# A Mamba-2 layer with an MLP behind it: the scan output built channel-major, decay rows spread by DMA

## The edit

In the first phase the scan output is built with channels in the partitions. For each chunk and half of the heads, TensorE multiplies the state (64 columns of one head as weights) with C scaled by the decay, and x with the masked decay matrix, both into the same PSUM region; the even head of a pair writes partitions 0 to 63 and the odd one 64 to 127. The cumulative decays and their exponentials are stored to HBM and loaded again, spread over 128 partitions, by DMA. GpSimd masks the decay matrices (`affine_select`), scales C, the state and x; the logarithm of dt goes into the bias of the exponential, which is now one ScalarE instruction per head and chunk. The skip product is made by ScalarE, z is projected channel-major and its SiLU is read from PSUM. In the second phase y is loaded channel-major, there are no transposes of it, and the mean square is formed by ScalarE squares, three GpSimd additions and a matmul with ones behind the output projection.

```diff
+                def store_decays(u):
+                    if u.exists():
+                        wait(sp, acs_ready, u, 1)
+                        sp.dma_start(acs[u.b].rearrange("k c h t -> h k c t"), acsT[:, :, :, :]
+                                     ).then_inc(acs_stored.sem, 16)
+                        wait(sp, acs_stored, u, 16)
+                def spread_decays(u, c, g):
+                    if u.exists():
+                        wait(sp, y_ps, u.back(1), c * G2 + g + 1)
+                        heads = slice(g * GH, (g + 1) * GH)
+                        for k, (dst, loaded) in enumerate(((e, e_loaded), (cx, cx_loaded))):
+                            row = acs[u.b, k, c, heads, :].rearrange("h t -> (h t)")
+                            sp.dma_start(dst[:, c, g].rearrange("p h t -> p (h t)"),
+                                         row.partition_broadcast(P)).then_inc(loaded[c][g].sem, 16)
...
+                def scale_inputs(u, c):
+                    if c == 0:
+                        wait(pool, x_tok_ready, u, PAIRS)
+                        wait(pool, ecum_ready, u, 1)
+                    wait(pool, st_ps, u.back(1), c * G2 + G2)
+                    pool.tensor_tensor(heads(xdd[:, c, :]), heads(x_tok[:, c, :]),
+                                       per_head(ecum[:, u.b, 0, c, :]), ALU.mult
+                                       ).then_inc(xdd_ready.sem, 1)
+                def keep_causal(u, c):
+                    if not u.exists():
+                        return
+                    for g in range(G2):
+                        wait(pool, e_loaded[c][g], u, 16)
+                    wait(pool, paced, u, c)
+                    pool.tensor_tensor(pace_pool[:, :], power_t[:, 0:1], power_t[:, 0:1], ALU.add
+                                       ).then_inc(paced.sem, 1)
+                    for g in range(G2):
+                        pool.affine_select(e[:, c, g], e[:, c, g], [[0, GH], [1, P]], ALU.is_ge, masked,
+                                           base=0, channel_multiplier=-1).then_inc(e_causal.sem, 1)
+                def scale_c(u, c, g):
+                    if not u.exists():
+                        return
+                    wait(pool, xc_ready, u, PAIRS)
+                    wait(pool, cx_loaded[c][g], u, 16)
+                    pool.tensor_tensor(cx[:, c, g], cx[:, c, g],
+                                       bcT[:, u.b, 1, chunk(c)].unsqueeze(1).to_broadcast([P, GH, P]),
+                                       ALU.mult).then_inc(cx_ready.sem, 1)
+                def decay_state(u, c):
+                    wait(pool, y_ps, u, c * G2 + G2)
+                    wait(pool, st_added, u, c * G2)
+                    pool.tensor_tensor(heads(state[:, u.b, :]), heads(state[:, u.b, :]),
+                                       per_head(ecum[:, u.b, 1, c, :]), ALU.mult
+                                       ).then_inc(st_decayed.sem, 1)
                 def step(u):
-                    for c in range(CH):
...
-                            ALU.mult).then_inc(xd_ready.sem, 1)
+                    n = u.ahead(1)
+                    scale_inputs(u, 0)
+                    keep_causal(u, 1)
+                    for g in range(G2):
+                        scale_c(u, 1, g)
+                    decay_state(u, 0)
+                    scale_inputs(u, 1)
+                    if n.exists():
+                        ln_root(n.ahead(1))
...
+                    keep_causal(n, 0)
+                    decay_state(u, 1)
+                    for g in range(G2):
+                        scale_c(n, 0, g)
...
+                def outputs(u, c, g):
+                    wait(pe, y_added, u if c else u.back(1), (1 - c) * G2 + g + 1 if not c else g + 1)
                     if c == 0:
-                        wait(pe, xc_ready, u, PAIRS)
...
-                              ).then_inc(off_ps.sem, 1)
+                        wait(pe, st_added, u.back(2), CH * G2)
+                    else:
+                        wait(pe, st_added, u, G2)
+                    wait(pe, x_tok_ready, u, PAIRS)
+                    wait(pe, cx_ready, u, c * G2 + g + 1)
+                    wait(pe, s_ready, u, c * G2 + g + 1)
+                    for p in range(GH // 2):
+                        halves = [(h, 2 * p + h, ps_y[g][h * HD:(h + 1) * HD, chunk(p)]) for h in range(2)]
+                        for h, head, out in halves:
+                            o = (g * GH + head) * HD
+                            pe.matmul(out, state[:, u.b, o:o + HD], cx[:, c, g, head, :],
+                                      start=True, stop=False)
+                        for h, head, out in halves:
+                            o = (g * GH + head) * HD
+                            ins = pe.matmul(out, x_tok[:, c, o:o + HD], e[:, c, g, head, :],
+                                            start=False, stop=True)
+                    ins.then_inc(y_ps.sem, 1)
...
+                    if more:
+                        project_dt(n)
+                        project_x(n, 0)
+                        transpose_dt(n)
+                        project_x(n, 1)
+                    outputs(u, 0, 0)
+                    if more:
+                        project_x(n, 2)
+                    outputs(u, 0, 1)
+                    if more:
+                        cumulate(n)
+                    for g in range(G2):
+                        new_state(u, 0, g)
+                    if more:
+                        project_x(n, 3)
+                        project_x(n, 4)
+                        project_z(n, 0)
+                    outputs(u, 1, 0)
+                    if more:
+                        project_z(n, 1)
+                    outputs(u, 1, 1)
+                    if more:
+                        project_z(n, 2)
+                        transpose_xn(n.ahead(1), 0)
+                        project_z(n, 3)
+                        for i in range(PAIRS - 1):
                             transpose_x(n, i)
+                    for g in range(G2):
+                        new_state(u, 1, g)
+                    if more:
+                        transpose_x(n, PAIRS - 1)
+                        transpose_xn(n.ahead(1), 1)
+                    c_dot_b(n)
...
+                def skip(u, g):
+                    wait(act, xT_ps, u, 2 * g + 2)
+                    for m in range(4 * g, 4 * g + 4):
+                        ins = act.activation(acc[:, u.b, m, :], acc[:, u.b, m, :], ACT.Copy,
+                                             scale=d_ch[:, m:m + 1])
+                    ins.then_inc(skip_ready.sem, 1)
...
                def decay_exp(u, c, g):
...
+                    for h in range(GH):
+                        head = g * GH + h
+                        ins = act.activation(e[:, c, g, h, :], e[:, c, g, h, :], ACT.Exp,
+                                             bias=bias_e[:, u.b, c, head:head + 1])
+                    ins.then_inc(e_ready.sem, 1)
...
+                    decay_exp(u, 0, 0)
                     if more:
                         raw_copy(n, 0)
                     decay_exp(u, 0, 1)
                     if more:
+                        softplus(n)
                         raw_copy(n, 1)
+                        log_dt(n)
                         raw_copy(n, 2)
+                        exp_cum(n)
+                    decay_exp(u, 1, 0)
                     if more:
                         raw_copy(n, 3)
+                    decay_exp(u, 1, 1)
+                    if more:
+                        raw_copy(n, 4)
                         silu_x(n, 0)
                         silu_x(n, 1)
+                        silu_z(n, 0)
                         silu_x(n, 2)
                         silu_x(n, 3)
+                        silu_z(n, 1)
                         silu_x(n, 4)
+                        silu_z(n, 2)
+                        silu_z(n, 3)
                         xn_high(n.ahead(1), 0)
                         x_tok_copy(n, 0)
                         x_tok_copy(n, 1)
                         x_tok_copy(n, 2)
                         x_tok_copy(n, 3)
+                        xn_high(n.ahead(1), 1)
                         x_tok_copy(n, 4)
+                        skip(n, 0)
+                        skip(n, 1)
...
+                def mask(u, c, g):
+                    wait(dve, e_ready, u, c * G2 + g + 1)
+                    if c == 0 and g == 0:
+                        wait(dve, cb_ps, u, 1)
+                    dve.tensor_tensor(e[:, c, g], e[:, c, g],
+                                      ps_c[:, chunk(c)].unsqueeze(1).to_broadcast([P, GH, P]), ALU.mult
                                       ).then_inc(s_ready.sem, 1)
...
+                def add_y(u, c, g):
+                    k = c * G2 + g + 1
+                    wait(dve, y_ps, u, k)
+                    wait(dve, skip_ready, u, g + 1)
+                    y = acc[:, u.b, 4 * g:4 * g + 4, chunk(c)]
```

(129 more changed lines are left out.)

643 lines of the change are left out of this document (223 added, 420 removed).

## The computation

```python
z, xBC, dt_raw = split(layernorm(x) @ in_proj_w.T)          # 1024, 1280, 16
xBC = silu(conv_b + causal_conv4(xBC)); x, Bm, Cm = split(xBC)
dt = softplus(dt_raw + dt_bias); A_cs = cumsum(dt * A, within the chunk)
Lmat = where(causal, exp(A_cs[i] - A_cs[j]), 0)
y = einsum((Cm @ Bm.T)[i, j] * Lmat * dt[j], x)             # within the chunk
y = y + einsum(Cm, state before the chunk) * exp(A_cs)
state = state * exp(A_cs[-1]) + einsum(dt * exp(A_cs[-1] - A_cs), Bm, x)
y = (y + x * D) * silu(z)
y = y * rsqrt(mean(y * y) + eps) * norm_w
x1 = u + y @ out_proj_w.T
out = x1 + square(relu(ternary_fc(ln(x1)) + gate * low_rank(ln(x1)))) @ ternary_proj
```

## The kernel as it stood

| | measured |
|---|---|
| median of 3 runs | 3221.95 us |
| span of the profiled execution | 3218.4 us |
| TensorE busy | 3125.1 us (97%) |
| VectorE busy | 2251.5 us (70%) |
| ScalarE busy | 1703.1 us (53%) |
| GpSimd busy | 256.5 us (8%) |
| DMA | 134.27 MB, q1 11.6% of 16 engines |
| moved, y to HBM and back | 64 times 512 KB, 32 times 1024 KB |
| from 100 to 1600 us, L530 (`intra`), TensorE | 1952 instructions, mean 271 ns |
| same stretch, L508 (`off_diagonal`) | 244, mean 618 ns |
| same stretch, L496 (`broadcast`) | 488, mean 314 ns |
| from 1760 to 3100 us, L1394 (`transpose_y`) | 460, mean 272 ns |

### Profiler output for the unedited kernel

The page is one execution under the profiler, slowest core; times in us unless marked ns, Lnnn a source line. Parts: engine busy times, 40 slices in busy tenths (PEclk is TensorE's granted clock), DMA queues, the critical chain, the costliest instruction groups (busy, mean ns, idle before and its releaser), DMA issues. The chain is left out here.

```text
span 3218.4 us, 55416 instructions
## 1 busy us (share of the span) xinstructions
PE 3125.1 (97%) x19320; PEld 2670.9 (83%) x19320; DVE 2251.5 (70%) x4300; ACT 1703.1 (53%) x3515; POOL 256.5 (8%) x260
## 2 busy tenths in 40 slices
PE   5999999999999999999967999999999999999999
PEld 5888888888888888888736888898888889888888
DVE  5898889888889888898866545554554555555454
ACT  4777777777777777777752322332333233233323
POOL 0111011011011110110100000000000000000000
PEclk9999999999999999999988999999999999999999
DMA  2010010010010100100041110111011011101100
GB/s 81 22 39 32 28 40 26 33 40 27 33 39 20 40 27 33 40 26 33 27 147 53 53 53 29 49 52 45 33 52 52 29 49 52 52 30 49 52 29 24
DMA packets 53585, 134.27 MB, mean 42 GB/s; under 512 B 8000, under 2 KB 8384, under 8 KB 52432
## 3 DMA queue, kind: packets, MB, share of 16 engines
q1 hardware_dynamic: 53472, 133.10, 11.6%
HBM read 82.75 MB, written 50.33 MB: 41 GB/s over the span
## 5 line engine op out<-in xcount | busy, mean ns | idle before, releaser
L1432 PE MATMUL q<-x2T_hi,fc 128*128 128x256 f32 x2048 | 519.2, 287 | 1.7 <-DVE zl L1594 1.0
L1433 PE MATMUL q<-x2T_lo,fc 128*128 128x256 f32 x2048 | 507.7, 281 | 0.0
L1444 PE MATMUL q<-proj,r_hi 128*128 128x512 f32 x1024 | 407.1, 398 | 0.0
L1444 PE MATMUL q<-proj,r_lo 128*128 128x512 f32 x1024 | 404.9, 395 | 0.0
L884 DVE SCALAR_TENSOR_TENSOR acc<-raw,cw,acc 128x256 f32<-128x256 f32 x960 | 393.3, 478 | 10.6 <-ACT acc L656 8.1
L109 PE MATMUL ps_x<-xnT_hi,w_hi 128*128 128x256 f32 x1280 | 392.7, 307 | 1.4 <-DVE xnT_lo L825 1.4
L1432 PEld LDWEIGHTS q<-x2T_hi,fc 128*128 128x128 f32 x2048 | 387.9, 189 | 2.4 <-DVE zl L1594 1.4
L1433 PEld LDWEIGHTS q<-x2T_lo,fc 128*128 128x128 f32 x2048 | 388.3, 190 | 0.0
L109 PE MATMUL ps_x<-xnT_hi,w_lo 128*128 128x256 f32 x1280 | 360.1, 281 | 0.0
L109 PE MATMUL ps_x<-xnT_lo,w_hi 128*128 128x256 f32 x1280 | 359.8, 281 | 0.0
L1490 ACT ACTIVATE x2T_hi<-q 128x512 fp32r<-128x512 f32 x64 | 34.9, 596 | 565.1 <-PE q L1413 565.1
(11 more groups left out here) (180 smaller groups left out, 6553.7 us busy)
## 6 DMA issues: line engine op xcount, KB each, us to landing
gated_dram<-y SPq DMA_DIRECT2D x64, 512.0 KB, 2.7
y_in<-gated_dram SPq DMA_DIRECT2D x32, 1024.0 KB, 6.1
x_in<-x_dram SPq DMA_DIRECT2D x32, 512.0 KB, 4.0
x<-x_dram SPq DMA_DIRECT2D x32, 512.0 KB, 3.7
out_dram<-o_buf SPq DMA_DIRECT2D x64, 256.0 KB, 2.1
w_raw<-w_in_dram SPq DMA_DIRECT2D x4, 1160.0 KB, 8.8
fc_src<-w_fc_dram SPq DMA_DIRECT2D x4, 1024.0 KB, 7.6
proj_src<-w_proj_dram SPq DMA_DIRECT2D x4, 1024.0 KB, 16.1
```

What stands on the lines that cost most here:

```text
L1432: pe.matmul(dst, w, xnT_hi[:, k, :], start=(k == 0), stop=False)
L1433: pe.matmul(dst, w, xnT_lo[:, k, :], start=False, stop=False)
L1444: ins = pe.matmul(ps_d[c][:, :], t[:, f, c * P:(c + 1) * P], proj[:, f, :], start=(f == 0 and t is r_hi), stop=(f == MF - 1 and t is r_lo))
```

## Measured

Run time went down by 3.7%.

The changed kernel took 3101.97 us (median; 3099.17 to 3104.58 in four runs) against 3221.52 us for the kernel before in the same comparison, a ratio of 0.9633 with a 95% interval of 0.9619 to 0.9646. The profiled execution spans 3097.4 us, 121 us less than before.

The account below looks back on a forecast made before the run. TensorE was taken to bound both phases. From 3222 us, 93 us off the first phase (2.9 us a unit) and 38 us off the second gave 3091 us, with a little for contention 3100 us, range 3010 to 3300.

Parts of the forecast that it names:

- The total: Whole kernel: 3222 - 93 - 38 = 3091 us, with a little for contention 3100 us; faster 0.64.
- The overlap of the column halves: First phase: 128 added output instructions take 6.9 us a unit if paired heads run at the same time, else 13.8 us.
- The work of TensorE: First phase, per unit: 12.1 us of instructions removed, 6.9 us added, so TensorE needs 43.2 us instead of 48.4.
- The length of a unit before: First phase of the kernel before: a unit takes 48.4 us, from 1500 us over 31 units.
- The waits of the first phase: Unit start: 2.3 us of TensorE waits for ScalarE's skip products and eight exponentials, then VectorE's mask, before the first output matmul.
- The second phase: Sixteen transposes of y per unit go, 56 us; column-sum matmuls return some 8 us, mean-square waits some 10; net 38 us.
- The way to slower: Column halves don't overlap, TensorE needs 50.1 us a unit plus 1.5 us waits, GpSimd delays VectorE: 3286 us; slower 0.33.
- GpSimd against VectorE: GpSimd's twelve wide operations a unit hold up VectorE, as where a multiply took 2.94 us beside a GpSimd one of 1.90.

## Afterwards

### Why the prediction was right

The main cause of the gain is that TensorE bounds both phases and has less to do. In the first phase its time per unit of 256 tokens, its waits left out, fell from 48.8 to 44.0 us, and that is so only because two heads that write opposite column halves run at the same time: the 128 instructions of the scan's output take 7.2 us a unit. With the same instructions reordered so that one column half is used at a time, the kernel took 3248.7 us instead of 3102.0, slower than the 3218.6 us of the kernel before in that comparison. In the second phase the sixteen transposes per unit are gone; with as many put back it took 3151.4 us.

- **The total.** 3100 us was forecast and 3102 measured. The direction and its cause were right; that the number is so close is in part luck. The first phase gained 71 us and not 93, the second 52 and not 38, and 9 us had been added for contention.
- **The overlap of the column halves.** Forecast at 6.9 us for the 128 instructions of a unit, with no row of the kernel before to show it; measured 7.2 us, in steps of 0.054 us, against 0.109 us one half at a time. The Trainium skill, page "TensorE: Matmul & The Clock Gate", Part 3, says that matmuls with M (the output rows) below 128, which leave part of the array idle, can be placed in different tiles of it and run concurrently. The traces agree: a rate of 2.0 times with two halves.
- **The work of TensorE (two terms mis-sized, in opposite ways).** 5.2 us a unit less were forecast, 12.1 us gone against 6.9 added, and 4.8 us less measured. Both sides were too small. The products that spread the decays were put at 0.12 us an instruction, 1.9 us a unit; in the kernel before, the sixteen of a unit delayed the projection products around them by 4.1 us (a pair by 0.61 us). The groups of output products delay theirs by 8.4 us with what is lost at their ends. With these two, 14.3 us go and 8.4 come, 5.9 us less; what takes it back to 4.8 was not found.
- **The length of a unit before.** Taken as 1500 us over 31 units, 48.4 us. From the first to the last cumulative product it was 49.2 us: 31 units in a window hold only 30 full intervals between them. The saving was worked out by differences, so this moved the level and hardly the gain.
- **The waits of the first phase (mis-sized, and their place missed in part).** 2.3 us a unit were put in, all at ScalarE's chain of skip products and exponentials ahead of the mask, on top of none; the kernel before already had 0.35 us. The trace after has 2.9 us: 1.2 us for the low half of the normalised input, at the very start of a unit, 0.5 for ScalarE's bias copies, 0.4 for the mask, the rest at transposes and as issue idle (idle time for which the profile shows no releaser). ScalarE's chain is real, as the kernel with the skip product on one column took 3066.0 us, 36 us less; but its skip products are worth 1.1 us a unit, not 2.3. The largest wait in the list is worth less than it looks: with the transpose that causes it moved ahead the kernel took 3093.5 us, and of the 37 us of that wait 13 us came back as waits for the mask and 19 us as issue idle. With both edits it took 3053.1 us.
- **The second phase (mis-sized).** 56 us were forecast for the transposes, of which 8 us were to go to the column-sum products and 10 us to waits of the later mean square. The transposes put back cost 49 us, the column-sum products take some 14 us, and the waits don't exist: TensorE was busy for all 1300 us of the stretch. In one unit that was read, the chain from the mean square to the normalised input ended at 2013.7 us, under the first half of the down projection, and TensorE took up its result at 2014.5 us. These terms make 35 us of the 52. Another 9 us are in output projection products of 512 columns that start 0.227 us apart and not 0.233, though the change leaves them alone; the cause of that, and where the rest lies, are open.
- **The way to slower.** It was put at 3286 us. With one column half at a time it was 3249. The unit of the first phase came out as put there, 51.7 against 51.6 us, but it had been 49.2 us before and not 48.4, and the second phase gained 14 us more than forecast.
- **GpSimd against VectorE.** The slowing was foreseen and is there: a convolution step rose from a mean of 478 to 581 ns. It didn't undo the gain. With the largest GpSimd item, the scaling of C at 9.9 us a unit, cut to 1.4 us, the kernel took 3100.8 us, the same; but the convolution step stayed at 582 ns, so what its slowing costs was not measured.

### What to carry to other kernels

Where TensorE is the bound, products that give only 64 output rows are worth laying out in pairs that write opposite halves of the partitions, and the pairs must be next to each other in the program: order alone was worth 147 us here. Price a small group of products by how far it pushes apart the ones around it, and not by its own step: 16 spreading instructions cost 4.1 us here and not 1.9. Count the length of a unit from one once-per-unit instruction to the next, and don't divide a window by a count. A labelled wait doesn't say what its removal brings: 37 us of one gave 8 us here, as the next wait stood right behind it, while shortening ScalarE's work gave 36 us, more than the 27 us of the two waits that it relieved.

### What the runs showed of the hardware

- Float32 products with 64 weight columns and 128 moving columns start every 0.109 us in one column half and every 0.054 us when two heads alternate between the halves. Their weight loads last 137 ns each, so they too ran beside the products.
- A VectorE operation with two SBUF inputs is held up by a GpSimd multiply: six convolution steps took 2.45 us alone and 5.76 us across 4.0 us of GpSimd. The Trainium skill, page "SBUF — State Buffer", section "SBUF: two separate sides", says that of the port pair that both use the engine that starts first has it for its whole instruction, and the other is blocked. The 3.3 us more agree with that.
- At one place between 100 and 1500 us, after TensorE had been idle for 2.80 us, the granted clock of the 6 us from 730 us was 0.72: some 3.4 us of it lay at the lower level, 1.2 of 2.4 GHz. The dt projection's instructions of 256 columns first started 0.12 us apart and then 0.21 us. The length of the idle time doesn't tell where this happens: the kernel before had one such place, behind 1.34 us of idle, and other waits of the kernel after, of up to 1.8 us, were not followed by one. Timeline and window of it:

```profile
730.76 0.32 PE L120 MATMUL ps_x<-xnT_hi,w_dt 128*48 128x256 f32 x1 [2.80 <-issue]
730.91 0.29 PE L121 MATMUL ps_x<-xnT_lo,w_dt 128*48 128x256 f32 x1
731.03 0.39 PE L120 MATMUL ps_x<-xnT_hi,w_dt 128*48 128x256 f32 x1
...
731.43 0.41 PE L120 MATMUL ps_x<-xnT_hi,w_dt 128*48 128x256 f32 x1
731.65 0.41 PE L121 MATMUL ps_x<-xnT_lo,w_dt 128*48 128x256 f32 x1
```

```profile
730.00:736.00 6.00, 5.24 (x32) 5.17 (x32) 0.98 (x2) 5.34 (x14) 6.00 (x6) 0.72 0.03 5
```

- Four times the DMA rate in the first phase, 125 against 32 GB/s, brought no wait of TensorE for a DMA from 100 to 1500 us.
- Two spreading instructions (48 rows, 256 columns) between projection products of the kernel before delayed these by 0.61 us, though instructions of 256 columns start 0.12 us apart elsewhere. The cause was not isolated.
